# Row maxima of the scores in two row lanes of 64, from two bf16 parts of queries and keys

**Profile.** The page is one execution under the profiler, slowest core; times in us unless marked ns, Lnnn a source line. Parts: engine busy times, 40 slices in busy tenths (PEclk is TensorE's granted clock), DMA queues, the critical chain, the costliest instruction groups (busy, mean ns, idle before and its releaser), DMA issues.

```text
span 395.1 us, 6276 instructions; the slowest of 8 cores (387.6 to 395.1 us)
## 1 busy us (share of the span) xinstructions
PE 358.8 (91%) x2290; PEld 189.4 (48%) x2290; DVE 291.3 (74%) x541; ACT 210.5 (53%) x338; POOL 136.9 (35%) x142
## 2 busy tenths in 40 slices
PE   0797998999899999999999999999999899699796
PEld 0686877656534433433433433433433233368675
DVE  3765997788889889789789779779779141539842
ACT  1624233331267566577567579568568668222831
POOL 1755787977240230244230239230234230200000
PEclk9998999999999999999999999999999999999969
DMA  8920238790298831342342241341011117400001
GB/s 211 324 102 2 69 92 203 176 244 21 47 238 223 225 98 34 77 108 64 75 137 65 72 136 54 84 136 56 4 55 56 50 66 144 123 0 0 2 1 53
DMA packets 22242, 38.78 MB, mean 98 GB/s; under 512 B 5316, under 2 KB 11972, under 8 KB 22212
## 3 DMA queue, kind: packets, MB, share of 16 engines
q1 hardware_dynamic: 21668, 38.26, 35.7%
q10 hardware_dynamic: 544, 0.13, 0.2%
HBM read 27.64 MB, written 10.60 MB: 97 GB/s over the span
## 4 chain that ended last, share of the span: by engine, by line
PE 67%; DVE 6%; ACT 5%; issue 3%; POOL 1%; ACTq 0%
PE bank L1105 18%; PE bank_pair L1088 15%; PE bank L207 13%; DVE row_max L239 3%; PE bank L214 3%; ACT probs L1034 3%; PE bank_pair L70 2%; PE bank_pair L72 2%; PE bank_pair L71 2%; PE bank L70 1%; PE pt L207 1%; ACT out_raw L939 1%; PE pu L70 1%; PE pu L72 1%; PE pu L71 1%
## 5 line engine op out<-in xcount | busy, mean ns | idle before, releaser
L1034 ACT ACTIVATE probs<-bank_pair 128x1024 f32<-128x1024 f32 (+1 forms) x192 | 147.4, 812 | 74.0 <-PE bank_pair L1088 73.7
L239 DVE TENSOR_REDUCE row_max<-bank 128x1 f32<-128x384 f32 (+3 forms) x152 | 91.4, 637 | 22.1 <-PE bank L214 21.1
L996 POOL TENSOR_SCALAR_AFFINE_SELECT probs<-probs 128x512 f32<-128x512 f32 x64 | 41.9, 655 | 162.9 <-ACT probs L1034 162.9
L1088 PE MATMUL bank_pair<-q_stack,k_stack 98*128 98x512 bf16 (+3 forms) x384 | 92.4, 327 | 3.5 <-ACT probs L1034 3.0
L207 PE MATMUL bank<-k_stack,q_stack 96*128 96x512 bf16 (+3 forms) x330 | 90.4, 329 | 1.3 <-DVE row_max_early_keys L239 0.6
L1105 PE MATMUL bank<-probs,v_group 128*32 128x512 f32 (+3 forms) x768 | 81.8, 498 | 2.9 <-ACT out_raw L939 2.8
L239 DVE TENSOR_REDUCE row_max_early_keys<-bank 128x1 f32<-128x512 f32 x112 | 71.1, 685 | 7.9 <-PE bank L207 7.8
L1088 PEld LDWEIGHTS bank_pair<-q_stack,k_stack 98*128 98x128 bf16 x384 | 30.2, 98 | 53.7 <-ACT probs L1034 26.4
L207 PEld LDWEIGHTS bank<-k_stack,q_stack 96*128 96x128 bf16 x330 | 29.9, 97 | 47.6 <-DVE row_max_early_keys L239 14.3
L214 PE MATMUL bank<-causal,ident_b 128*128 128x128 bf16 (+2 forms) x152 | 36.9, 243 | 0.0
L1105 PEld LDWEIGHTS bank<-probs,v_group 128*32 128x32 f32 x768 | 15.5, 108 | 29.5 <-ACT probs L1034 14.8
(11 more groups left out here) (210 smaller groups left out, 499.3 us busy)
## 6 DMA issues: line engine op xcount, KB each, us to landing
out_by_group<-out_raw SPq DMA_DIRECT2D x7, 512.0 KB, 2.6
w_in<-in_w_in SPq DMA_DIRECT2D x12, 256.0 KB, 8.3
q_stack<-q_parts SPq DMA_DIRECT2D x16, 192.0 KB, 3.5
k_stack<-k_parts SPq DMA_DIRECT2D x16, 192.0 KB, 3.6
q_stack<-in_x SPq DMA_DIRECT2D x8, 256.0 KB, 7.2
q_stack<-q_parts SPq DMA_DIRECT2D x16, 128.0 KB, 3.4
k_stack<-k_parts SPq DMA_DIRECT2D x16, 128.0 KB, 3.4
values<-in_x SPq DMA_DIRECT2D x1, 2048.0 KB, 17.9
```

The costliest lines, as they stand in the source:

```text
L239: dve.reduce_max(to, bank[:, 0:heads * width].rearrange("p (h k) -> p h k", h=heads), AX.X).then_inc(s.s_taken, 1)
L996: pool.affine_select(out=t, in_=t, compare_op=ALU.is_ge, fill=0.0, base=0, pattern=[[0, z.GH], [1, P]], channel_multiplier=-1).then_inc(s_ ...
L1034: act.activation(probs[step % RING][:, 2 * pair:2 * pair + 2, 0:w], st[pair][:, :, 0:w], ACT.Exp, scale=z.HD ** -0.5).then_inc(s_exp, 1)
L1088: mm = pe.matmul(st[pair][:, h % 2, 0:z.CT - q0(step)], ks[g % RING][0:z.ROWS + MP, kb // z.TT, h, kb % z.TT * P:(kb % z.TT + 1) * P], qs[ ...
```

**Old kernel.**

| | before |
|---|---|
| time, median of 3 runs | 397.3 us (393.47 to 397.51) |
| profiled execution | 396.9 us |
| its span, slowest of 8 cores | 395.1 us (cores 387.6 to 395.1) |
| granted TensorE clock, mean of a core | 0.983 to 0.987 |
| TensorE busy | 358.8 us, 91% |
| VectorE busy | 291.3 us, 74% |
| ScalarE busy | 210.5 us, 53% |
| GpSimd busy | 136.9 us, 35% |
| score matmuls of the maxima pass, L207 | 90.4 us |
| score matmuls of the attention, L1088 | 92.4 us |
| values weighed, L1105 | 81.8 us |

**Computes.**

```python
h = layernorm(x)
q, k, v = h @ wq, h @ wk, h @ wv            # 32 heads of 16, rotary embedding on q and k
scores = einsum('bhqd,bhkd->bhqk', q, k) / sqrt(16)
scores = where(causal, scores, finfo.min)
out = einsum('bhqk,bhkd->bhqd', softmax(scores), v)
x = x + out @ wo
# then, on layernorm(x): a 512 x 512 matmul and 8 low-rank adapters of rank 64,
# weighted by a softmax gate per batch row
return x + h2 @ W_org.T + delta
```

**Modification.** The maxima pass no longer takes a matmul over 96 rows for each head. Rows 0 to 63 of the stacks now hold the four products of the two upper parts for heads 0 and 1, rows 64 to 127 the same for heads 2 and 3, and a tile of the maxima reads 64 rows alone. The order of the tiles alternates between the lanes, and no tile holds heads of both, so the narrowest diagonal tiles hold 2 heads instead of 4 (12 instead of 11 tiles on the diagonal of a chunk). The causal mask stays a matmul over 128 rows in each diagonal tile. The attention's scores take their remaining products from the 32 rows beside (98 rows for heads 0 and 1, 128 for heads 2 and 3). A chunk of the stacks is loaded by 16 transfers instead of 6, the maxima rows by 2 instead of 1, and slots of the maxima pass are rounded so that a pair stays together: 2 items after the first scores of a step, 2 after the second, the rest after the values. The stores of the parts move ahead on SyncE's queue.

```diff
-Q_RUNS = [(0, 3), (0, 2), (0, 1)]
-K_PARTS = [(0, 3), (1, 2), (2, 1)]
-STACK_LOADS = len(Q_RUNS) + len(K_PARTS)
+LANE = 64
+REST = [64, 0]
+NEG = [96, 32]
+DEPTH = [98, 128]
+STACK_LOADS = 16
...
     def load(s, sp, g, tc):
 
         z, par = s.z, g % RING
-        own_q, own_k = (s.parts[n][g + tc * z.G].rearrange("s f e h t -> (s f e) (h t)") for n in "qk")
-        row = 0
-        for part, n in Q_RUNS:
-            sp.dma_start(s.q[par][row:row + z.HD * n, tc].rearrange("p h t -> p (h t)"),
-                         own_q[z.HD * part:z.HD * (part + n)].rearrange("(n p) t -> p n t", p=z.HD)).then_inc(s.s_loaded[par][tc], DMA)
-            row += z.HD * n
-        row = 0
-        for part, times in K_PARTS:
-            src = own_k[z.HD * part:z.HD * (part + 1)].rearrange("(p a) t -> p a t", a=1)
-            sp.dma_start(s.k[par][row:row + z.HD * times, tc].rearrange("p h t -> p (h t)"),
-                         src.broadcast_to([z.HD, times, z.GH * z.CT])).then_inc(s.s_loaded[par][tc], DMA)
-            row += z.HD * times
+        for r in range(2):
+            heads, cols = slice(2 * r, 2 * r + 2), slice(2 * r * z.CT, 2 * (r + 1) * z.CT)
+            q, k = (t[par][:, tc, heads].rearrange("p h t -> p (h t)") for t in (s.q, s.k))
+            own_q, own_k = (s.parts[n][g + tc * z.G].rearrange("s f e h t -> s (f e) (h t)")[:, :, cols] for n in "qk")
+
+            def put(to, row, src):
+                sp.dma_start(to[row:row + 2 * z.HD], src).then_inc(s.s_loaded[par][tc], DMA)
+
+            for a in range(2):
+                one = own_q[a].rearrange("p (a t) -> p a t", a=1).broadcast_to([z.HD, 2, 2 * z.CT])
+                put(q, LANE * r + 2 * z.HD * a, one)
+                put(k, LANE * r + 2 * z.HD * a, own_k[1:3].rearrange("s p t -> p s t"))
+            for to, own in ((q, own_q), (k, own_k)):
+                for n in range(2):
+                    sp.dma_start(to[REST[r] + z.HD * n:REST[r] + z.HD * (n + 1)], own[2 * n]).then_inc(s.s_loaded[par][tc], DMA)
+
+    def fixed_rows(s, pool, n):
+
+        pool.memset(s.k[n][NEG[0]:NEG[0] + 32, :, 0:2, :], 1.0)
+        pool.memset(s.k[n][NEG[1]:NEG[1] + 32, :, 2:4, :], 1.0)
+        pool.memset(s.q[n][NEG[1]:NEG[1] + 32, :, 2:4, :], 0.0).then_inc(s.s_ones, 1)
...
-                    n = z.CT // width
-                    for h in range(0, z.GH, n):
-                        yield qc, qt, kc, width, h, min(n, z.GH - h)
+                    n = min(z.CT // width, 2)
+                    for h in range(0, 2, n):
+                        for r in range(2):
+                            yield qc, qt, kc, width, 2 * r + h, n
...
-                        if k == min(at + (2 if key == (0, z.NC - 1) else 5), len(whole) - 1)]
+                        if k == min(at + (2 if key == (0, z.NC - 1) else 4), len(whole) - 1)]
...
+        s.mates = {k for k, (kind, g, t) in enumerate(s.items) if kind == "tile" and t[4] >= 2}
         s.before = s.turn_at[0, z.NC - 1] + 1
         s.until = [s.last_tile[min(g + 2, z.G - 1), 0 if g + 2 < z.G else z.NC - 1] + 1 for g in range(z.G)]
         for g in range(3):
-            s.until[g] = s.before + (s.until[2] - s.before) * (g + 1) // 3
+            s.until[g] = s.whole(s.before + (s.until[2] - s.before) * (g + 1) // 3)
         s.until[z.G - 2:] = [len(s.items)] * 2
+
+    def whole(s, k):
+
+        return k + (k in s.mates)
...
+            lane = slice(LANE * (h0 // 2), LANE * (h0 // 2 + 1))
             for j in range(heads):
-                mm = pe.matmul(bank[:, j * width:(j + 1) * width], s.stacks.q[par][0:z.ROWS, qc, h0 + j, qt * P:(qt + 1) * P],
-                               s.stacks.k[par][0:z.ROWS, kc, h0 + j, 0:width],
+                mm = pe.matmul(bank[:, j * width:(j + 1) * width], s.stacks.q[par][lane, qc, h0 + j, qt * P:(qt + 1) * P],
+                               s.stacks.k[par][lane, kc, h0 + j, 0:width],
                                start=(j == 0), stop=(kc < qc), skip_group_check=True)
...
-        act.dma_start(s.stacks.q[g % RING][s.z.ROWS:s.z.ROWS + MP, qc], s.rows[qc][:, :]).then_inc(s.s_rows[qc], DMA)
+        wait(act, s.stacks.s_ones, max(2, g + 1) if g < RING else 0)
+        half = s.ROWS // 2
+        for r in range(2):
+            act.dma_start(s.stacks.q[g % RING][NEG[r]:NEG[r] + MP, qc, 2 * r:2 * r + 2],
+                          s.rows[qc][half * r:half * (r + 1), :]).then_inc(s.s_rows[qc], DMA)
...
-        EARLY_CUTS = CUTS // 8
-        MAX_CUTS = [row_max.before * max(0, n - EARLY_CUTS) // (CUTS - EARLY_CUTS) for n in range(CUTS + 1)]
+        EARLY_CUTS = CUTS // 4
+        MAX_CUTS = [row_max.whole(row_max.before * max(0, n - EARLY_CUTS) // (CUTS - EARLY_CUTS)) for n in range(CUTS + 1)]
...
-            for n in range(NU - 1):
+            for n in range(z.SG):
                 store_unit(sp, n)
             load_first_stacks(0, 0)
-            store_unit(sp, NU - 1)
+            for n in range(z.SG, NU):
+                store_unit(sp, n)
             load_first_stacks(0, 1)
+            store_unit(sp, NU)
             load_first_stacks(1, 0)
-            store_unit(sp, NU)
+            store_unit(sp, NU + 1)
             load_first_stacks(1, 1)
-            store_unit(sp, NU + 1)
+            for n in range(NU + 2, len(UNITS)):
+                store_unit(sp, n)
...
-                                   ks[g % RING][0:z.ROWS + MP, kb // z.TT, h, kb % z.TT * P:(kb % z.TT + 1) * P],
-                                   qs[g % RING][0:z.ROWS + MP, qc, h, q0(step):], start=True, stop=True)
+                                   ks[g % RING][0:DEPTH[pair], kb // z.TT, h, kb % z.TT * P:(kb % z.TT + 1) * P],
+                                   qs[g % RING][0:DEPTH[pair], qc, h, q0(step):], start=True, stop=True)
...
-                    a, d = lo + (hi - lo + 3) // 4, hi - (hi - lo) // 4
+                    a, d = (min(row_max.whole(lo + n), hi) for n in (2, 4))
```

More of the change, by code:

```diff
@@ L146, in __init__ @@
         s.top2 = sb("row_max_early_keys", [P, 2, z.GH, z.TT], F32)
-        s.neg = sb("neg_parts", [P, z.NC, MP, z.GH, z.TT], BF16)
+        s.neg = sb("neg_parts", [P, z.NC, 2, MP, z.GH // 2, z.TT], BF16)
         s.rows = [sb(f"neg_rows{n}", [s.ROWS, P], BF16) for n in range(z.NC)]
@@ L186, in slot @@
         if g == s.z.G - 2:
-            return tuple(min(lo + s.SPREAD[n], hi) for n in (step, step + 1))
-        return tuple(lo + (hi - lo) * s.SPREAD[n] // s.SPREAD[-1] for n in (step, step + 1))
+            return tuple(min(s.whole(lo + s.SPREAD[n]), hi) for n in (step, step + 1))
+        return tuple(s.whole(lo + (hi - lo) * s.SPREAD[n] // s.SPREAD[-1]) for n in (step, step + 1))
     def fill(s, pe, banks, lo, hi):
@@ L199, in fill @@
                 pe.wait_ge(s.s_neg, MP * (z.NC * g + what + 1))
-                pe.transpose(bank[0:s.ROWS, 0:P // 2].bitcast(BF16), s.neg[:, what].rearrange("p s h t -> p (s h t)"),
+                pe.transpose(bank[0:s.ROWS, 0:P // 2].bitcast(BF16), s.neg[:, what].rearrange("p r m h t -> p (r m h t)"),
                              s.c["ident_b"][:, :]).then_inc(s.s_item, 1)
@@ L218, in negate @@
         base = MP * (s.z.NC * g + qc)
-        m = s.top[:, g % 2, qc].rearrange("p h t -> p (h t)")
-        part = [s.neg[:, qc, n].rearrange("p h t -> p (h t)") for n in range(MP)]
+        m = s.top[:, g % 2, qc].rearrange("p (r h) t -> p r (h t)", r=2)
+        part = [s.neg[:, qc, :, n].rearrange("p r h t -> p r (h t)") for n in range(MP)]
         dve.tensor_scalar(part[0], m, -1.0, None, ALU.mult).then_inc(s.s_neg, 1)
@@ L232, in take @@
             if kind == "turn":
-                wait(dve, s.s_rows[what], DMA * g)
+                wait(dve, s.s_rows[what], 2 * DMA * g)
                 dve.tensor_copy(s.rows[what][:, :], bank[0:s.ROWS, 0:P // 2].bitcast(BF16)).then_inc(s.s_taken, 1)
@@ L460, in layer_kernel @@
         block = keep.enter_context(nc.Block())
-        store_unit = project_phase(nc, z, c, x, w_in, rope, stacks, row_max, values, block, sem)
+        project_phase(nc, z, c, x, w_in, rope, stacks, row_max, values, block, sem)
         stacks.third(sb)
@@ L472, in layer_kernel @@
         singles = [keep.enter_context(nc.psum_tensor(f"bank{n}", [P, z.CT], F32)) for n in range(4, 8)]
-        attention_phase(nc, z, c, x, (w_o, down_t, w_org, up, wq, keys_t), stacks, row_max, values, finish, pairs, singles, block, sem,
-                        store_unit)
+        attention_phase(nc, z, c, x, (w_o, down_t, w_org, up, wq, keys_t), stacks, row_max, values, finish, pairs, singles, block, sem)
         banks = [pair[:, n] for pair in pairs for n in range(2)] + [bank[:, :] for bank in singles]
@@ L556, in v_bank, with piece @@
             return v_banks[n % len(v_banks)]
+        def piece(n, part):
+            keys = UNITS[n][1] // z.SG
+            return parts[n % HOMES][:, 2 - part if keys else part]
         def store_unit(sp, n):
@@ L620, in part3 @@
             eng.wait_ge(s_p2, n + 1)
```

(20 more changed lines are left out.)

**Effect.** Change in run time: +12.2%.

The kernel after takes 443.67 us (median; 442.83 to 447.88) against 396.46 us for the kernel before on the same chip: 47.2 us more, a ratio of 1.122 with a 95% interval of 1.112 to 1.133. The profiled execution's slowest core has a span of 442.1 us.

A forecast was written before the change was run, and what follows sets the result against it. The prediction took TensorE to set the pace in the attention stage, busy 38.8 of 40 us. Its sum was 397 - 14 (overlap) + 43 (shape changes) + 2 (extra tiles) = 428 us, lowered to a likeliest 418, range 387 to 436.

The forecast's parts named there:

- main mechanism: In the attention stage with the maxima filled in between, added changes of the array's shape cost TensorE more than overlapping lanes save.
- the 16 transfers for a stack: Loads of the stacks, 16 instead of 6: slack of more than a step, booked at 1 to 3 us in the first groups.
- The price and the number of changes: On TensorE, masked tiles make 384 changes of shape, unmasked pairs some 100: about 480 at 0.09 us, 43 us.
- The gain from lanes side by side: Only unmasked tiles overlap on TensorE: 8 pairs in each of 8 groups, 64 x 0.22 = 14 us at most.
- The discount: From 428 to 418 us: some changes fall where TensorE waits anyway, and row lanes may cost less than column lanes.
- VectorE's 2 us for the extra tiles: Sixteen more tiles of the maxima cost VectorE 0.69 us for a whole bank, perhaps 2 us, mostly hidden.
- The strongest way to the other side: Changes between 64 and 128 rows cost nothing; the 14 us come nearly whole, 386 us. Faster by over 1%: chance 0.25.

**Why the forecast of slower held and its size did not.**

The prediction was 418 us, from 387 to 436; measured were 443.7 us, against 396.5 us before. The direction and the main mechanism held, the time fell outside the range. Two steps failed: the granted clock was not in the sum at all, and the 16 transfers for a stack were taken as almost free.

**The main cause: changes of the array's shape.** TensorE holds a matmul of another shape back until the running one is through, and its weight load, hidden otherwise, comes after. A masked tile of 384 keys takes 0.43 us instead of 0.22 us, because it goes from a lane of 64 rows to the causal matmul over 128 rows and back. The program has 686 such changes where the kernel before has 214. With the kernel before altered only so that the maxima's matmuls read 64 rows instead of 96, the time went to 458.3 us, 1.145 times before; 33 of the 57 us that its slowest core took longer are left when its lower clock is taken out. With the kernel after altered so that they read 96 rows, it went from 443.7 to 417.6 us at the same mean clock. The Trainium skill, "TensorEngine Tiling (Array Packing)", section Key Properties, says that changing the tiling mode, and not just the tile, drains TensorE; the trace agrees, at 0.09 to 0.11 us a change.

**The price and the number of changes** were taken as 0.09 us and about 480, 43 us in all. 472 are added, and one takes 0.093 to 0.109 us where TensorE waits for nothing else, 44 to 51 us. The price had been read from the column lanes of the kernel before and carried over to row lanes. That step held, with a price up to 8 us too low in the sum.

**The gain from lanes side by side** was put at 14 us, with all 64 pairs of neighbouring tiles that have no mask. In the trace of the slowest core 39 pairs start within 0.01 us of each other, some 8 us; in 23 others the second matmul starts 0.31 us or more after the first, since it waits for VectorE to free its bank. This term was 6 us too large.

**The discount** of 10 us, from a sum of 428 us to a likeliest 418 us, was given for changes that fall into waits, and for row lanes that might cost less than column lanes. The second reason was wrong. To see the size, compare one core at the same mean clock, core 3 (0.987 before, 0.988 after): 390.0 us before, less 8, plus 50 and 2 is 434 us, and its span is 428.3 us. So some 6 us are hidden, or more if the transfers cost anything there. This core alone takes 38 us longer than before, where the forecast had 21 us.

**The granted clock was not in the sum; this step failed.** In the kernel before it stayed at 1.00 from 40 to 340 us on every core. In the kernel after it fell to 0.91 and 0.92 in the windows 240 to 280 and 280 to 320 us of the slowest core, and to 0.86 from 105 to 130 us: 40 x 0.09 + 40 x 0.08 + 25 x 0.14 = 10 us. The cores of the same execution say as much: 442.1 us at a mean clock of 0.958, 428.3 us at 0.988.

**The 16 transfers for a stack were booked at 1 to 3 us, with "slack of more than a step"; this step failed too.** With VectorE's 2 us for the extra tiles, the sum holds 2 us for both. Alone, in the kernel before, the transfers cost 4.3% (416.5 us), because SyncE's queue needs about half a microsecond for each and holds up the first stacks and then a store that ScalarE waits for; TensorE waited 4.7, 2.2 and 7.5 us, and its clock fell to 0.50 during the last wait and stayed there for 5 us behind it. And with 96 rows everywhere in the kernel after, which leaves the lanes and their changes of shape out, the kernel still took 417.6 us, 4.8% over before. How much of the 47 us in the kernel after is the transfers' is open: on its slowest core TensorE waits 2.0 us for a stack and 0.5 us for the raw outputs, and no run has the lanes with 6 transfers. They are likely what holds every repair at 418 us: with the mask put into the lane, which takes away 219 changes and lets masked pairs overlap, the kernel took 418.3 us, with 96 rows everywhere 417.6 us, with lanes in the unmasked tiles alone 418.5 us.

The corrections read from the kernel after add up: 418, plus 10 for the clock, 6 for the overlap, up to 8 for the price and 4 of the discount is up to 446 us. No run shows this sum, and it leaves the transfers as they were booked, so the near agreement with 443.7 us does not prove its terms.

**The strongest way to the other side**, that a change between 64 and 128 rows costs nothing, is refuted by the 0.21 us in each masked tile and by the 14.5% of the 64 rows alone.

**What to carry to other kernels.**

Before a matmul is moved to a part of the array, count the changes of shape in TensorE's order of instructions, and price one from the spacing of neighbours where the kernel has any shape change already; two lanes can pay only in runs without a full-array matmul between them, and only if both output banks are free at that time. Keep the mask, the transposes and whatever else is mixed in within the same shape. When a stack is laid out anew, count the transfers on its queue as well: a store that sits behind them can become the next limit. And put the clock into the sum: a wait of TensorE can cost more than its own length when the clock falls in it.

**What was not expected of the hardware.**

The weight load of a matmul in another shape begins 0.09 to 0.11 us after the last column of the one before, much the same from 64 to 128 rows (0.095 to 0.106), back (0.096 to 0.109), and to the column lanes of 32 (0.093 to 0.106). Matmuls in the two row lanes do run side by side: two of 512 columns are listed with 0.39 us together, as one alone is, and the load of the next shape comes 0.32 us after their start. The Trainium skill, "TensorE: Matmul & The Clock Gate", section Part 3: Packing small matmuls — row/col tiling, has them start within some nanoseconds of each other; here both carry the same start time of 98.82 us in two banks.

The granted clock fell more in kernels with half-filled rows: means of 0.932 to 0.953 by core with 64 rows in the kernel before, against 0.983 to 0.987 for that kernel itself. In the slowest core of the kernel after it fell after a stretch in which TensorE was busy 2.8 of 4 us:

```profile
268.00:272.00 4.00, 2.79 (x18) 0.81 (x17) 2.50 (x6) 4.00 (x6) 4.00 (x3) 1.00 0.20 62
272.00:276.00 4.00, 4.00 (x21) 1.07 (x20) 2.89 (x6) 3.08 (x5) 4.00 (x4) 0.58 0.24 74
276.00:280.00 4.00, 4.00 (x14) 0.61 (x12) 2.61 (x4) 1.51 (x2) 1.14 (x1) 0.50 0.14 54
```

0.50 is the lower of its two levels, 1.2 GHz, and it came while TensorE was called busy all the time. A window of the kernel before with 2.70 of 4 us busy, at 106 us, was not followed by a fall.

Half-filled rows are not needed for a fall: in the kernel before with 16 transfers, whose score matmuls read 96 rows or more, the clock went to 0.50 during a wait of 7.5 us. And idle time alone does not explain all of them: with 64 rows in the kernel before, the clock went to 0.50 at 116 us and stayed there for 48 us, although TensorE had been busy 3.82 and 3.25 us in the two windows of 4 us ahead of it, while in the kernel before itself windows of 3.63 and 2.51 us, from 104 to 112 us, were followed by none. Whether the half-filled rows bring such a fall stays open.
